# Expert selection in a scan kernel: eleven small VectorE operations spread over positions 30 to 35, the expert's load and first stage placed behind them

## The chip, the cores and the metric

One Trainium2 chip, one core. The metric is the device time of one execution in microseconds. The core has TensorE (matmuls, PE in the profile), VectorE (DVE), ScalarE (ACT), GpSimd (POOL) and SyncE (SP), which here issues nearly all DMAs.

## The reference

One transformer block on x of 4 x 1024 tokens x 256, all in float32: a modulated layer norm, a selective state space (Mamba) block, another modulated layer norm, and a feed-forward with one of eight experts, chosen per batch row of 1024 tokens by that row's last token.

```python
h = _layernorm(x) * (1 + ca) + sa
x = x + ga * attn(h)      # in_proj, causal conv of 4 taps, silu, x_proj, softplus(dt), scan over L with 16 states, gate, out_proj
h = _layernorm(x) * (1 + cb) + sb
last = h[:, -1, :]
logits = gelu(last @ Wp1 + bp1) @ Wp2 + bp2
sel = argmax(softmax(logits))                        # one expert of eight for each batch row
g = gelu(h @ W1[sel] + b1[sel])                      # "up"
out = ((g @ W2[sel]) + b2[sel]) @ Wo + bo            # "down", then Wo
x = x + gb * (h + 0.3 * out)
```

## The kernel before

**Tiling.** The 4096 tokens are cut into eight sections S = 0 to 7 of 512 tokens, two for each batch row b. A section runs its scan over 16 slots, one for each state n, and a slot over four positions p = 0 to 3, one for each 128 of the 512 inner channels. So a section has 64 positions, slot 7 is positions 28 to 31, slot 8 is 32 to 35. Every engine walks the same loop over slots and positions and asks tables which further steps stand at a position. The order of each engine is written out by these tables; engines are coupled by semaphores alone.

**The scan.** For slot i, GpSimd makes du * B in two products of 128 x 1024 (product, L558), at p = 0 and p = 2 of the slot before, into one of three buffers h. ScalarE makes exp(delta * A) (L676) one position ahead into one of two PSUM tiles pA. VectorE scans at each position (L938, 128 x 512). TensorE turns three quarters of the finished slot into PSUM tile pH at p = 0, 1, 2 of the next slot (turn, L1140), VectorE adds each, times C, to y at p = 1, 2, 3 (add_tile, L948: "the sum"). The last quarter is multiplied by C on GpSimd at p = 1 (scale_tile, L567: "z") and added up by TensorE (L1148). A product waits until the buffer's old slot has been turned three times: the first product for slot i waits for the last turn of slot i - 3.

**What runs beside it.** pre steps prepare the next section: at 28 to 39 the convolution as matmuls (conv0 to conv3, L1226), its copies on ScalarE (conv3_out at 40), silu_x and silu_g at 41; VectorE's statistics of the section after next at 35 and 36 (ln1, ln1b, L922) and ln2a, ln2b at 41 (L984, L990: layer norm on 128 x 256 tiles). Section 6 has none of ln1, ln1b, ln2a and ln2b at these positions, since there is no section 8. post steps run the second half of the block for pieces of 256 tokens, one each half section H = 2S + pos // 32. POST_POS has two tables, for even and odd H.

**Selection.** In the first half of sections 2, 4 and 6 (H = 4, 8, 12) the table has xhT 25, sel0 27, sel0_out 28, sel1 29 (TensorE: logits into bank pq), sel1_out 30, sel_exp 31, sel 31. On VectorE sel1_out at 30 is three operations (L1063 to L1067) and sel at 31 eight (L1071 to L1086), each waiting for the one before it by s_sch; between them ScalarE takes the exponential (sel_exp, L869). Numbered in order: c0 add the bias, c1 maximum, c2 subtract (TENSOR_SCALAR), c3 reciprocal of the sum, c4 multiply (TENSOR_SCALAR), c5 maximum, c6 compare (TENSOR_SCALAR), c7 SCALAR_TENSOR_TENSOR with iota8, c8 minimum, c9 add, c10 cast to an integer (sel_i). All work on one partition and eight numbers or one. At a position VectorE does the scan, then the sum, then pre steps, then post steps. For the last batch row the selection stands in TAIL, behind the loop.

**The load.** SyncE walks the positions too, ahead of the others as far as its waits let it. At position 31 of those sections it does load_expert: it waits for c10, reads sel_i, and issues w_1, b1_c (L482, L483, waited for by up0), w_2 and b2_c. Behind stand load_piece at 33 (yg_c, hx_c), fetches of b_bc and c_bc at 37 (and every 8 positions), and load_batch at 42.

**The first stage.** In the half section that follows (H = 5, 9, 13) the second table has up0 at 4, so position 36: up0 36, up0b 37, up0_out 38, up1 38, up1b 39, up1_out 40 (up on TensorE L1297, copies on ScalarE L824, both halves through bank pq), gelu at 41, down from 45. At a position TensorE does pre steps, post steps and then turns; ScalarE does the exponential, then pre, then post.

```python
                        pe.wait_ge(s_e1, 32 * (b + 1))
```

This wait in up0 (kk == 0) is for w_1 and b1_c.

Of the kernel before, what the change touches and what calls it, by code (L numbers as in the profile page):

```python
# [8 lines left out]
ALU = mybir.AluOpType  # L9
AX_X = mybir.AxisListType.X  # L10
# [4 lines left out]
DI, NS, R, KC = 512, 16, 128, 4  # L15
NE, F = 8, 512
EPS = 1e-5
KD, KI = D // P, DI // P
# [3 lines left out]
SLOTS = NSEC * NS  # L22
# [41 lines left out]
POST_POS = (  # L64
    dict(up0=0, up0b=1, up0_out=2, up1=2, up1b=3, up1_out=4, gelu=6, down=8, downa=9, downb=10, downc=11, down_out=12,
         eout=13, eoutb=14, fin=15, oproj=16, oproja=17, oprojb=18, oprojc=19, x1=20, x1_rs=21, xh=24, xhT=25, xhT_out=26,
         sel0=27, sel0_out=28, sel1=29, sel1_out=30, sel_exp=31, sel=31),
    dict(up0=4, up0b=5, up0_out=6, up1=6, up1b=7, up1_out=8, gelu=9, down=13, downa=14, downb=15, downc=16, down_out=17,
         eout=18, eoutb=19, fin=20, oproj=21, oproja=22, oprojb=23, oprojc=24, x1=25, x1_rs=26, xh=29, xhT=30, xhT_out=31),
)  # L70


EXTRA_POS = {(3, 0): dict(oproj=22, oproja=23, oprojb=24, oprojc=25, x1=27, x1_rs=28, xh=30, xhT=32, xhT_out=33),
# [21 lines left out]
CONV_STEPS = [f"conv{kk}{h}" for kk in range(KI) for h in ("", "b", "c")]  # L95
B_STEPS = ("up0", "up0b", "up0_out", "up1", "up1b", "up1_out", "gelu", "down", "downa", "downb", "downc", "down_out",
           "eout", "eoutb", "fin")
SEL_STEPS = ("sel0", "sel0_out", "sel1", "sel1_out", "sel_exp", "sel")


def tail_order():
# [19 lines left out]
def build(nc, x, norm_w, norm_b, in_proj_w, conv_w, conv_b, x_proj_w, dt_proj_w, dt_proj_b, A_log, D_param,  # L121
          out_proj_w, Wp1, bp1, Wp2, bp2, W1, b1, W2, b2, Wo, bo, c, wmod, out):
    ctx = ExitStack()
    with ctx:
# [175 lines left out]

        def post_steps(S, pos):
            H, table, pos2 = 2 * S + pos // 32, POST_POS[pos // 32], pos % 32
            a, b = H - 4, H - 5
            out_ = []
            if H % 4 == 1:
                out_ += [(s, (H // 4,)) for s in PREP_POS if PREP_POS[s] == pos2]
            if b >= 0:
                out_ += [(s, B_ORDER[b]) for s in B_STEPS if table[s] == pos2]
            if S == NSEC - 1:
                out_ += [(s, piece) for piece, at in EXTRA_POS.items() for s in at if at[s] == pos]  # L310
            if 0 <= a < len(B_ORDER) - 5:
                out_ += [(s, B_ORDER[a]) for s in A_STEPS + (SEL_STEPS if a % 4 == 0 else ()) if table[s] == pos2]
            return out_
# [51 lines left out]
        bcT = hn[:, :, :].rearrange("p j d -> p (j d)")[0:2 * NS, TL:2 * TL]  # L365

        AHEAD = 42

        def exp_place(i, dt):

# [6 lines left out]
        def _(sp):  # L377
# [123 lines left out]
            for S in range(NSEC):  # L501
                for pos in range(64):
                    H, pos2 = 2 * S + pos // 32, pos % 32
                    i = NS * S + pos // KI
                    if pos % 8 == 5:
                        if 2 <= (i + 3) // 2 < SLOTS // 2:
                            fetch_b((i + 3) // 2)
                        if (i + 1) // 2 < SLOTS // 2:
                            fetch_c((i + 1) // 2)
                    if pos == 9 and S > 0:  # L510
                        store_gated(S - 1)
                    if H >= 4 and pos2 == (11 if H % 4 == 0 else 1):
                        load_piece(B_ORDER[H - 4])
                    if S == NSEC - 1 and pos == 12:
                        load_last()
                    if H % 4 == 1 and pos2 == 10:
                        load_batch(H // 4)
                    if H >= 5 and pos2 == (17, 23)[H % 2]:
                        store(B_ORDER[H - 5])
                    if H >= 4 and H % 4 == 0 and pos2 == 31:  # L520
                        load_expert(H // 4 - 1)
                    for step, k in pre_steps(S, pos):
                        pre(step, k)
# [139 lines left out]
        def _(act):  # L663
# [223 lines left out]
            for i in range(SLOTS):  # L887
                for p in range(4):
                    scan_part(i, p)
                    for step, k in pre_steps(i // NS, 4 * (i % NS) + p):  # L890
                        pre(step, k)
                    for step, piece in post_steps(i // NS, 4 * (i % NS) + p):
                        post(step, piece, False)
            for i in (SLOTS, SLOTS + 1):
                for p in range(4):
                    scan_part(i, p)
# [4 lines left out]
        def _(dve):  # L901
# [57 lines left out]
                                        sres[:, S % 2, :, at], ALU.mult).then_inc(s_gt, 1)  # L959

            def scan_part(i, p):
                if i < SLOTS:
                    scan(i, p)
                j = i - 1
                if 0 <= j < SLOTS and p > 0:
                    add_tile(j, p - 1)
                for S in (i // NS - 1, i // NS):
                    for lt, (slot, at) in enumerate(((1, 1), (1, 2), (2, 0), (2, 1))):
                        if 0 <= S < NSEC and (i, p) == (NS * (S + 1) + slot, at):
                            gate(S, lt)  # L970
# [62 lines left out]
            def post(step, piece, tail):  # L1033
# [23 lines left out]
                if step == "fin":  # L1057
                    dve.wait_ge(s_eo, m + 1)
                    nc.vector.tensor_tensor(w.x1, w.x1, bk("eout")[:, :].rearrange("p (j d) -> p j d", j=JC), ALU.add  # L1059
                                            ).then_inc(s_fin, 1)  # L1060
                if step == "sel1_out":
                    dve.wait_ge(s_s1, b + 1)
                    nc.vector.tensor_tensor(sel[:, 0, :], bk("sel1")[0:1, 0:NE], bp2_r[:, :], ALU.add).then_inc(s_sch, 1)  # L1063
                    dve.wait_ge(s_sch, 10 * b + 1)
                    nc.vector.reduce_max(sel[:, 3, 1:2], sel[:, 0, :], AX_X).then_inc(s_sch, 1)
                    dve.wait_ge(s_sch, 10 * b + 2)
                    nc.vector.tensor_scalar(sel[:, 1, :], sel[:, 0, :], sel[:, 3, 1:2], None, ALU.subtract  # L1067
                                            ).then_inc(s_sch, 1)
                if step == "sel":
                    dve.wait_ge(s_se, b + 1)  # L1070
                    nc.vector.reciprocal(sel[:, 3, 2:3], sel[:, 3, 0:1]).then_inc(s_sch, 1)  # L1071
                    dve.wait_ge(s_sch, 10 * b + 4)
                    nc.vector.tensor_scalar(sel[:, 4, :], sel[:, 2, :], sel[:, 3, 2:3], None, ALU.mult).then_inc(s_sch, 1)
                    dve.wait_ge(s_sch, 10 * b + 5)
                    nc.vector.reduce_max(sel[:, 3, 3:4], sel[:, 4, :], AX_X).then_inc(s_sch, 1)
                    dve.wait_ge(s_sch, 10 * b + 6)
                    nc.vector.tensor_scalar(sel[:, 5, :], sel[:, 4, :], sel[:, 3, 3:4], None, ALU.is_ge).then_inc(s_sch, 1)
                    dve.wait_ge(s_sch, 10 * b + 7)
                    nc.vector.scalar_tensor_tensor(sel[:, 6, :], iota8[:, :], -float(NE), sel[:, 5, :], ALU.add, ALU.mult
                                                   ).then_inc(s_sch, 1)  # L1080
                    dve.wait_ge(s_sch, 10 * b + 8)
                    nc.vector.tensor_reduce(sel[:, 3, 4:5], sel[:, 6, :], AX_X, ALU.min).then_inc(s_sch, 1)
                    dve.wait_ge(s_sch, 10 * b + 9)
                    nc.vector.tensor_scalar(sel[:, 3, 5:6], sel[:, 3, 4:5], float(NE), None, ALU.add).then_inc(s_sch, 1)
                    dve.wait_ge(s_sch, 10 * b + 10)
                    nc.vector.tensor_copy(sel_i[:, :], sel[:, 3, 5:6]).then_inc(s_si, 1)  # L1086

            def modulation():

# [343 lines left out]
```

## Time and profile before

| | |
|---|---|
| median of 3 runs | 1208.62 us (1204.94 to 1213.3) |
| the profiled execution's own time | 1211.13 us |
| its span, first to last instruction | 1209.3 us |
| mean granted TensorE clock | 0.895 of full speed |
| operations of a selection on VectorE | 11, four times (sections 2, 4, 6 and the tail) |

The profile is of one execution. Busy shares are means over the span. A time line lists instructions of one engine with start and duration in us; equal ones in a row are merged with their count, and the time in brackets is the engine's idle time before it and what released it. A duration holds whatever the instruction waits for inside itself; the next instruction of the engine can start somewhat before the end shown. Section 2 runs from about 328 to 465 us, section 4 from 598 to 741, section 6 from 874 to 1015.

### The profile page before, as it was taken

The numbers are of one execution on the slowest core, as the hardware profiler recorded it, in microseconds if no ns is written. First come the engines' busy times: TensorE is split into PE (matmuls) and PEld (weight loads), VectorE is DVE, ScalarE is ACT, GpSimd is POOL, SyncE is SP. The second block draws the span as 40 slices with busy tenths as digits, with TensorE's granted clock in tenths as the row PEclk, the third lists the DMA queues.
The fourth block names the chain that finished last, engine by engine and source line by source line (L and its number), as shares of the span: only waits on it lengthen the run. The fifth ranks groups of instructions, "written<-read, shape, count | busy, mean of one in ns | idle before, by whom it ended". The sixth has DMA issues, their size and how long they took to land.

```text
span 1209.3 us, 13986 instructions
## 1 busy us (share of the span) xinstructions
PE 931.2 (77%) x4280; PEld 625.3 (52%) x4280; DVE 1034.1 (86%) x1306; ACT 703.3 (58%) x1148; POOL 940.6 (78%) x578
## 2 busy tenths in 40 slices
PE   4857874887578786997789696897789696777778
PEld 1334433543454465654665465654565455655666
DVE  2588998999899989998999989999889879999720
ACT  1535575556655676567666577467766476457342
POOL 5078979997999599796989599797989679789200
PEclk8977987898799898998799798998899898889799
DMA  5012210320132402231032402230122412411011
GB/s 147 25 61 90 81 37 30 101 79 24 44 124 73 140 33 70 88 105 46 31 114 92 139 33 70 88 105 24 53 105 70 132 40 70 157 70 35 1 44 35
DMA packets 64827, 87.79 MB, mean 73 GB/s; under 512 B 15722, under 2 KB 52590, under 8 KB 63726
## 3 DMA queue, kind: packets, MB, share of 16 engines
q1 hardware_dynamic: 61570, 86.89, 22.0%
q8 instruction: 35, 0.57, 0.2%
q10 hardware_dynamic: 3184, 0.02, 0.2%
q14 instruction: 38, 0.31, 0.1%
HBM read 70.80 MB, written 16.09 MB: 72 GB/s over the span
## 4 chain that ended last, share of the span: by engine, by line
PE 29%; DVE 18%; POOL 17%; issue 14%; ACT 4%; DVEq 0%; POOLq 0%; ACTq 0%
POOL h L558 8%; DVE h L938 6%; DVE y L948 5%; PE pH L1140 5%; PE pp L1226 4%; PE pq L1310 4%; POOL z L567 3%; PE pq L1297 3%; POOL delta L600 2%; PE pp L1213 2%; PE pp L1244 2%; DVE hm L984 2%; PE pY L1148 2%; PE pA L1297 1%; POOL du L604 1%
## 5 line engine op out<-in xcount | busy, mean ns | idle before, releaser
L558 POOL TENSOR_TENSOR h<-du,b_bc 128x1024 f32<-128x1024 f32 x256 | 604.6, 2375 | 110.1 <-PE pH L1140 68.4
L676 ACT ACTIVATE pA<-delta,A_c 128x512 f32<-128x512 f32 x484 | 332.0, 691 | 259.5 <-DVE h L938 257.9
L1140 PE MATMUL pH<-ident,h 128*128 128x128 f32 x1536 | 257.9, 299 | 112.8 <-DVE y L948 83.4
L938 DVE TENSOR_TENSOR_SCAN h<-pA,carry,h 128x512 f32<-128x512 f32 x244 | 306.8, 1271 | 15.9 <-ACT pA L676 15.7
L938 DVE TENSOR_TENSOR_SCAN h<-pA,h 128x512 f32<-128x512 f32 x240 | 288.0, 1212 | 36.0 <-ACT pA L676 32.0
L948 DVE SCALAR_TENSOR_TENSOR y<-pH,C_t,y 128x512 f32<-128x512 f32 x384 | 280.0, 729 | 24.5 <-PE pH L1140 23.9
L1140 PEld LDWEIGHTS pH<-ident,h 128*128 128x128 f32 x1536 | 197.2, 153 | 194.6 <-DVE y L948 123.6
L567 POOL TENSOR_TENSOR z<-h,c_bc 128x512 f32<-128x512 f32 x128 | 169.3, 1322 | 12.6 <-DVE h L938 12.6
L1213 PE MATMUL pp<-hnT,w_in 128*128 128x512 f32 x248 | 126.2, 607 | 7.2 <-ACT hnT L725 3.7
L1148 PE MATMUL pY<-ident,z 128*128 128x128 f32 x512 | 86.7, 297 | 44.3 <-POOL z L567 44.2
L1226 PE MATMUL pp<-xpre,diag_w 128*128 128x512 f32 x224 | 115.0, 628 | 0.0
L1148 PEld LDWEIGHTS pY<-ident,z 128*128 128x128 f32 x512 | 67.5, 153 | 83.0 <-POOL z L567 58.0
L1244 PE MATMUL pp<-xs,w_x 128*128 128x512 f32 (+1 forms) x120 | 70.3, 729 | 21.6 <-ACT xs L768 21.6
L1297 PE MATMUL pq<-h2T,w 128*128 128x256 f32 x192 | 54.4, 409 | 11.3 <-issue 6.2
L1310 PE MATMUL pq<-g,w 128*128 128x256 f32 x192 | 56.5, 424 | 2.2 <-ACT g L829 2.2
L1226 PEld LDWEIGHTS pp<-xpre,diag_w 128*128 128x128 f32 x224 | 40.0, 203 | 25.0 <-issue 25.0
L1213 PEld LDWEIGHTS pp<-hnT,w_in 128*128 128x128 f32 x248 | 40.7, 194 | 23.1 <-issue 13.1
L1297 PEld LDWEIGHTS pq<-h2T,w 128*128 128x128 f32 x192 | 36.9, 205 | 28.7 <-issue 10.4
L1244 PEld LDWEIGHTS pp<-xs,w_x 128*128 128x128 f32 (+1 forms) x120 | 21.9, 199 | 55.8 <-issue 54.2
L1352 PE MATMUL pq<-w_out,yg_c 128*128 128x256 f32 x176 | 46.2, 391 | 3.7 <-DVE x L1059 3.7
L1310 PEld LDWEIGHTS pq<-g,w 128*128 128x128 f32 x192 | 36.6, 208 | 17.8 <-issue 10.8
L582 POOL TENSOR_TENSOR rs_p<-mv_p,eps_c 128x4 f32<-128x4 f32 x8 | 6.7, 841 | 48.2 <-DVE mv_p L927 48.2
(214 smaller groups left out, 1265.0 us busy)
## 6 DMA issues: line engine op xcount, KB each, us to landing
b_bc<-brow_d SPq DMA_DIRECT2D x64, 512.0 KB, 3.6
c_bc<-crow_d SPq DMA_DIRECT2D x64, 128.0 KB, 4.0
yg_d<-yg_s SPq DMA_DIRECT2D x7, 1024.0 KB, 4.2
yg_c<-yg_d SPq DMA_DIRECT2D x12, 512.0 KB, 5.6
w<-in_L_ffn_W SPq DMA_DIRECT2D x8, 512.0 KB, 4.0
x_t<-in_L_attn_x SPq DMA_DIRECT2D x7, 512.0 KB, 4.4
hx_d<-x_t SPq DMA_DIRECT2D x7, 512.0 KB, 2.9
hx_c<-hx_d SPq DMA_DIRECT2D x12, 256.0 KB, 5.7
```

The lines of the kernel that those rows point to most:

```text
L558: gp.tensor_tensor(h[:, i % HB, two, :], du[:, S % 2, two, :], b_bc[:, i // 2 % 2, i % 2:i % 2 + 1, :].to_broadcast((P, 2, TL)), ALU.mult) ...
L567: gp.tensor_tensor(z[:, j % ZB, :, :], h[:, j % HB, :, LA * P:], c_bc[:, j // 2 % 2, j % 2:j % 2 + 1, :].to_broadcast((P, KI, P)), ALU.mul ...
L676: nc.scalar.activation(exp_place(i, dt), delta[:, S % 2, dt, :], ACT.Exp, scale=A_c[:, dt, n:n + 1]).then_inc(s_dA, 1)
L938: nc.vector.tensor_tensor_scan(h[:, i % HB, dt, :], exp_place(i, dt), h[:, i % HB, dt, :], first, ALU.mult, ALU.add).then_inc(s_scan, 1)
L948: nc.vector.scalar_tensor_tensor(y[:, S % 2, lt, :], pH[(NV * j + lt) % 2][:, :], C_t[:, S % 2, lt, n:n + 1], y[:, S % 2, lt, :], ALU.mult ...
L1140: last = nc.tensor.transpose(pH[(NV * j + lt) % 2][:, dt * P:(dt + 1) * P], h[:, j % HB, dt, lt * P:(lt + 1) * P], ident[:, :])
L1148: last = nc.tensor.matmul(pY[:, dt * P:(dt + 1) * P], z[:, j % ZB, dt, :], ident[:, :], start=False, stop=(j % NS == NS - 1), is_transpose ...
L1213: last = nc.tensor.matmul(bank_of(k, name)[:, :], w_in[:, kd, part + kk * P:part + (kk + 1) * P], hnT[:, kd, :], start=(kd == 0), stop=(kd ...
L1226: last = nc.tensor.matmul(bank_of(k, name)[:, :], diag_w[:, kk, tap, :], xpre[:, kk, tap:tap + TL], start=(tap == 0), stop=(tap == KC - 1))
L1244: last = nc.tensor.matmul(bank_of(k, name)[0:rows, :], w_x[:, kk, cols], xs[:, kk, :], start=(kk == 0), stop=(kk == KI - 1))
L1297: last = nc.tensor.matmul(bk(step[:3])[:, (kk % 2) * CH:(kk % 2 + 1) * CH], w_1[:, kd, kk * P:(kk + 1) * P], w.h2T[:, kd, :], start=(kd == ...
L1310: last = nc.tensor.matmul(bk("down")[:, kd * CH:(kd + 1) * CH], w_2[:, kk, kd * P:(kd + 1) * P], w.g[:, kk, :], start=(kk == 0), stop=(kk ...
```

## The change

The eleven operations are put into a function select(c, ...), one operation a call, with the same waits and results as before. In sections 2, 4 and 6 SEL_OPS places them inside scan_part: at each position some stand between the scan and the sum (part 0) and some behind the sum (part 1): c0 and c1 at 30, c2 at 31, c3 at 32, c4 and c5 at 33, c6 and c7 at 34, c8, c9 and c10 at 35. At 32, where there is no sum, c3 follows the scan. sel_exp moves from 31 to 32 on ScalarE. load_expert moves on SyncE from 31 to 35, behind load_piece at 33. In the half section that follows, NEXT_POS replaces the table: up0 and up0b both at 38, up0_out and up1 at 39, up1b at 40, up1_out at 41; all other steps keep their places. The tail keeps its order.

```diff
-         sel0=27, sel0_out=28, sel1=29, sel1_out=30, sel_exp=31, sel=31),
+         sel0=27, sel0_out=28, sel1=29),
...
+NEXT_POS = dict(POST_POS[1], up0=6, up0b=6, up0_out=7, up1=7, up1b=8, up1_out=9)
...
-SEL_STEPS = ("sel0", "sel0_out", "sel1", "sel1_out", "sel_exp", "sel")
+SEL_STEPS = ("sel0", "sel0_out", "sel1")
+
+SEL_OPS = {(30, 0): (0,), (30, 1): (1,), (31, 0): (2,), (32, 1): (3,), (33, 0): (4,), (33, 1): (5,), (34, 0): (6,),
+           (34, 1): (7,), (35, 0): (8,), (35, 1): (9, 10)}
...
         def post_steps(S, pos):
             H, table, pos2 = 2 * S + pos // 32, POST_POS[pos // 32], pos % 32
+            if H % 4 == 1:
+                table = NEXT_POS
...
+        def selecting(S):
+            return S % 2 == 0 and S >= 2
...
-                    if H >= 4 and H % 4 == 0 and pos2 == 31:
+                    if H >= 5 and H % 4 == 1 and pos2 == 3:
                         load_expert(H // 4 - 1)
...
                     scan_part(i, p)
...
+                    if selecting(S) and pos == 32:
+                        post("sel_exp", (S // 2 - 1, 3), False)
...
             def scan_part(i, p):
+                S, pos = i // NS, KI * (i % NS) + p
+                ops = [SEL_OPS.get((pos, part), ()) if selecting(S) and i < SLOTS else () for part in range(2)]
                 if i < SLOTS:
                     scan(i, p)
+                for c in ops[0]:
+                    select(c, S // 2 - 1, pq)
                 j = i - 1
                 if 0 <= j < SLOTS and p > 0:
                     add_tile(j, p - 1)
+                for c in ops[1]:
+                    select(c, S // 2 - 1, pq)
...
-                if step == "sel1_out":
+                if step in ("sel1_out", "sel"):
+                    for c in range(3) if step == "sel1_out" else range(3, 11):
+                        select(c, b, bk("sel1"))
+
+            def select(c, b, bank_):
+
+                if c == 0:
                     dve.wait_ge(s_s1, b + 1)
...
+                elif c == 3:
                     dve.wait_ge(s_se, b + 1)
...
+                else:
+                    dve.wait_ge(s_sch, 10 * b + c)
```

## Rows read from the trace of the kernel before

**Rows 1.** The page, busy time, share of the span and instructions of each engine.

```profile
PE 931.2 (77%) x4280; PEld 625.3 (52%) x4280; DVE 1034.1 (86%) x1306; ACT 703.3 (58%) x1148; POOL 940.6 (78%) x578
```

**Rows 2.** Time line of VectorE, section 4 (start us, us, engine, line, operation).

```profile
657.47 1.21 DVE L938 TENSOR_TENSOR_SCAN h<-pA,h 128x512 f32<-128x512 f32 x1
658.60 0.73 DVE L948 SCALAR_TENSOR_TENSOR y<-pH,C_t,y 128x512 f32<-128x512 f32 x1
659.24 0.14 DVE L1063 TENSOR_TENSOR sel<-pq,bp_r 1x8 f32<-1x8 f32 x1
...
659.60 1.34 DVE L1067 TENSOR_SCALAR sel<-sel 1x8 f32<-1x8 f32 x1
...
662.81 0.44 DVE L1073 TENSOR_SCALAR sel<-sel 1x8 f32<-1x8 f32 x1
...
663.47 1.00 DVE L1077 TENSOR_SCALAR sel<-sel 1x8 f32<-1x8 f32 x1
664.51 2.26 DVE L1079 SCALAR_TENSOR_TENSOR sel<-iota,sel 1x8 f32<-1x8 f32 x1
...
667.16 0.14 DVE L1086 CAST sel_i<-sel 1x1 int32<-1x1 f32 x1
...
674.35 1.21 DVE L938 TENSOR_TENSOR_SCAN h<-pA,h 128x512 f32<-128x512 f32 x1
```

**Rows 3.** Time line of GpSimd, section 4; idle time before it in brackets.

```profile
658.57 4.67 POOL L558 TENSOR_TENSOR h<-du,b_bc 128x1024 f32<-128x1024 f32 x2
663.18 1.28 POOL L567 TENSOR_TENSOR z<-h,c_bc 128x512 f32<-128x512 f32 x1
664.41 2.34 POOL L558 TENSOR_TENSOR h<-du,b_bc 128x1024 f32<-128x1024 f32 x1
671.53 2.35 POOL L558 TENSOR_TENSOR h<-du,b_bc 128x1024 f32<-128x1024 f32 x1 [4.78 <-PE pH L1140]
```

**Rows 4.** Time line of VectorE, section 2.

```profile
381.88 1.21 DVE L938 TENSOR_TENSOR_SCAN h<-pA,h 128x512 f32<-128x512 f32 x1
...
384.01 3.37 DVE L1067 TENSOR_SCALAR sel<-sel 1x8 f32<-1x8 f32 x1
...
390.10 2.08 DVE L1077 TENSOR_SCALAR sel<-sel 1x8 f32<-1x8 f32 x1
```

**Rows 5.** Time line of GpSimd, section 2.

```profile
382.70 4.67 POOL L558 TENSOR_TENSOR h<-du,b_bc 128x1024 f32<-128x1024 f32 x2
```

**Rows 6.** Time line of TensorE, section 4.

```profile
658.10 2.74 PE L1226 MATMUL pp<-xpre,diag_w 128*128 128x512 f32 x6
...
670.28 1.11 PE L1140 MATMUL pH<-ident,h 128*128 128x128 f32 x4 [5.35 <-DVE y L948]
671.19 4.92 PE L1226 MATMUL pp<-xpre,diag_w 128*128 128x512 f32 x6
```

**Rows 7.** Busy time by windows, section 4; the value behind (x3) is the granted clock.

```profile
671.00:677.00 6.00, 6.00 (x14) 3.02 (x13) 5.96 (x14) 2.36 (x5) 3.78 (x3) 0.62 0.95 297
```

**Rows 8.** Time line of GpSimd, section 4, slots 9 and 10.

```profile
683.16 2.36 POOL L558 TENSOR_TENSOR h<-du,b_bc 128x1024 f32<-128x1024 f32 x1 [2.77 <-issue]
...
686.70 4.86 POOL L558 TENSOR_TENSOR h<-du,b_bc 128x1024 f32<-128x1024 f32 x2
```

**Rows 9.** Time line of VectorE, section 4, position 41.

```profile
688.02 4.61 DVE L984 SCALAR_TENSOR_TENSOR hm<-x_t,mv_p,pre_row 128x256 f32<-128x256 f32 x4
```

**Rows 10.** Time line of SyncE's queue, section 4.

```profile
668.64 0.40 SPq L483 DMA_DIRECT2D b_c<-in_L_ffn_b  x1
```

**Rows 11.** The line that loads b1_c, all four times.

```profile
DMA to landing us min/median/max: 3.8/3.9/4.4
```

**Rows 12.** Time line of VectorE, section 6.

```profile
933.17 1.21 DVE L938 TENSOR_TENSOR_SCAN h<-pA,h 128x512 f32<-128x512 f32 x1
```

**Rows 13.** Time line of GpSimd, section 6.

```profile
959.25 2.36 POOL L558 TENSOR_TENSOR h<-du,b_bc 128x1024 f32<-128x1024 f32 x1 [6.13 <-PE pH L1140]
```

**Rows 14.** DMA issues by line from 392 to 412: KB each, us to landing.

```profile
b_bc<-brow_d SPq DMA_DIRECT2D x1, 512.0 KB, 7.2
```

More of the change, by code:

```diff
@@ L891, in _ @@
                         pre(step, k)
-                    for step, piece in post_steps(i // NS, 4 * (i % NS) + p):
+                    S, pos = i // NS, 4 * (i % NS) + p
+                    for step, piece in post_steps(S, pos):
                         post(step, piece, False)
+                    if selecting(S) and pos == 32:
+                        post("sel_exp", (S // 2 - 1, 3), False)
             for i in (SLOTS, SLOTS + 1):
@@ L1060, in post @@
                                             ).then_inc(s_fin, 1)
-                if step == "sel1_out":
-                    dve.wait_ge(s_s1, b + 1)
[L1063 to L1068, printed above, removed]
@@ L1069, in post @@
-                if step == "sel":
-                    dve.wait_ge(s_se, b + 1)
[L1071 to L1086, printed above, removed]
@@ new lines, in post @@
+                if step in ("sel1_out", "sel"):
[3 more added lines that the diff above has]
+                if c == 0:
+                    dve.wait_ge(s_s1, b + 1)
+                elif c == 3:
+                    dve.wait_ge(s_se, b + 1)
+                else:
+                    dve.wait_ge(s_sch, 10 * b + c)
+                if c == 0:
+                    last = nc.vector.tensor_tensor(sel[:, 0, :], bank_[0:1, 0:NE], bp2_r[:, :], ALU.add)
+                if c == 1:
+                    last = nc.vector.reduce_max(sel[:, 3, 1:2], sel[:, 0, :], AX_X)
+                if c == 2:
+                    last = nc.vector.tensor_scalar(sel[:, 1, :], sel[:, 0, :], sel[:, 3, 1:2], None, ALU.subtract)
+                if c == 3:
+                    last = nc.vector.reciprocal(sel[:, 3, 2:3], sel[:, 3, 0:1])
+                if c == 4:
+                    last = nc.vector.tensor_scalar(sel[:, 4, :], sel[:, 2, :], sel[:, 3, 2:3], None, ALU.mult)
+                if c == 5:
+                    last = nc.vector.reduce_max(sel[:, 3, 3:4], sel[:, 4, :], AX_X)
+                if c == 6:
+                    last = nc.vector.tensor_scalar(sel[:, 5, :], sel[:, 4, :], sel[:, 3, 3:4], None, ALU.is_ge)
+                if c == 7:
+                    last = nc.vector.scalar_tensor_tensor(sel[:, 6, :], iota8[:, :], -float(NE), sel[:, 5, :], ALU.add,
+                                                          ALU.mult)
+                if c == 8:
+                    last = nc.vector.tensor_reduce(sel[:, 3, 4:5], sel[:, 6, :], AX_X, ALU.min)
+                if c == 9:
+                    last = nc.vector.tensor_scalar(sel[:, 3, 5:6], sel[:, 3, 4:5], float(NE), None, ALU.add)
+                if c == 10:
+                    last = nc.vector.tensor_copy(sel_i[:, :], sel[:, 3, 5:6])
+                last.then_inc(s_si if c == 10 else s_sch, 1)
```

## The prediction

> **What bounds the kernel now.** I read the page first, then the time lines of each engine around a selection, then the issue and landing times of the expert's load. VectorE is the busiest engine, 1034.1 of 1209.3 us [rows 1]. It takes its work in order, so in the loop whatever it does between two scans moves the end, unless it would have waited there anyway. A section is 64 positions; a position is one scan and, in three of four, one sum. The time line shows a scan starting 1.13 us before what follows it (657.47 to 658.60) and a sum 0.64 us (658.60 to 659.24) [rows 2]. The loop holds three selections, in sections 2, 4 and 6; the fourth runs behind the loop, by the unchanged TAIL.
>
> Selection is eleven operations on eight numbers or one, c0 to c10. Undisturbed, one costs about 0.18 us (659.24 to 659.60 for two), 2.0 us for all eleven. In section 4 the first three take 659.24 to 660.86, and the other eight, behind scan and sum of position 31 (660.86 + 1.13 + 0.64 = 662.63), last to 667.30: 6.2 us [rows 2]. The 4.2 us above 2.0 are waiting inside instructions. L1067 (c2) lasts 1.34 us and ends with GpSimd's product (658.57 + 2.33 = 660.90); L1073 (c4) 0.44, to the end of the next product; L1077 (c6) 1.00, to that of z (664.4); L1079 (c7) 2.26, with the product from 664.41 to 666.75 [rows 2, 3]. So such an operation, even on eight numbers, waits until GpSimd's running operation is over. In section 2 c2 missed the seam between two products (385.03) and lasted 3.37 us, to the end of the second; c6 took 2.08 [rows 4, 5].
>
> The second half of the price is on TensorE. VectorE's long block leaves it without work for 5.35 us; behind that six matmuls of L1226 take 4.92 us, against 2.74 for six before it [rows 6]. The clock granted from 671 to 677 is 0.62, mostly the lower of its two levels, 1.2 and 2.4 GHz [rows 7]. TensorE then reaches the third turn of slot 8 (position 38) late; that turn releases GpSimd's next product, at 683.16 [rows 8].
>
> That turn decides what follows. The product of 683.16 is followed by z and two more products, from 686.70 to 691.56 [rows 8]. VectorE's ln2a, ready at 688.02, lasts 4.61 us, because it is held through these two [rows 9]. What moves the turn moves the end; what VectorE gains beyond that it loses again in ln2a.
>
> **The change, part by part.** No operation is added or removed; the eleven cost 2.0 us per selection either way. What can change is how long c2, c4, c6 (TENSOR_SCALAR on eight) and c7 (SCALAR_TENSOR_TENSOR) wait for GpSimd, TensorE's pause, and whether the expert's weights are there in time.
>
> Section 4 by hand, from scan 30 at 657.47. VectorE: scan 30, c0, sum, c1, scan 31: 1.13 + 0.18 + 0.64 + 0.18 + 1.13 gives 660.73. c2 waits for the seam at 660.90: 0.2. Sum, scan 32, c3, scan 33: 664.1. c3 needs ScalarE's exponential, which has from 661 to 662.7. c4 waits for the end of z at 664.41: 0.3. Sum, c5, scan 34: 666.6. The product of 664.41 ends at 666.75, so c6 waits 0.2. Behind it the turns of slot 7 are done, since the sum of position 33 releases the last of them, and the next product starts at once (before, GpSimd was idle here for 4.78 us [rows 3]). c7 waits for it, to 669.3: 1.7. Scan 35, c8, sum, c9, c10: 671.8, which I call T. The waits are 2.4 us instead of 4.2. Before, the same point of the order (ahead of position 35's statistics, 0.66 us before scan 36 at 674.35 [rows 2]) was 673.7: VectorE is 1.9 us early.
>
> Then the load. Before, b1_c was issued 1.34 us behind c10 (667.30 to 668.64) [rows 2, 10] and landed 3.8 to 4.4 us later, 3.9 in the median [rows 11]. The same behind T gives T + 5.3. TensorE without its pause can reach up0 of position 38 at about T + 3.7: from scan 35's end (670.7) four convolution steps at the warm pace (0.43 for each of the matmuls counted in [rows 6], two to a step: 0.86 each), then z and two turns of about 0.44 each. So it waits some 1.6 us. That wait is new. Queued behind it on TensorE are up0b, the third turn of slot 8, conv3c and up1; VectorE's sum of position 39 and GpSimd's product wait for that turn. up0 and up0b take 0.86 each, the turn 0.44, handing over 0.2: T + 7.7 = 679.5. Before, its product started at 683.16 [rows 8]. Gain of section 4: 3.6 us, rounded down to 3.5.
>
> When is that turn due? VectorE reaches sum 39 at T + 7.5 (statistics 0.66, scan 36 1.13, statistics 1.04, twice scan and sum 1.77, scan 39 1.13), so in sections 2 and 4 its own stall is 0.2 us. Section 6 has no statistics; the due time is T + 5.8 and the stall 1.9 us. up1_out goes behind the silus of position 41, out of the way of the exponentials that scan 41 needs; what that gives lies ahead of ln2a and inside the turn's account.
>
> Section 6 has scan 30 at 933.17 and, so far as the selection goes, the pattern of section 4: T = 947.5, the turn at 955.2, where GpSimd's product started at 959.25 [rows 12, 13]: 3.9 us, the smaller cover included. Section 2 is less lucky. Its pair of products starts 0.82 us behind scan 30 (381.88 to 382.70) instead of 1.10 [rows 4, 5], so c2 comes at 385.14, 0.1 us behind the start of the second product, and waits 2.2 us; c4 waits 0.5; c6 meets the start of the next and waits 0 or 2.2. T is 396.2 or 398.4, the gain 3.7 or 1.5; I take 2.0, near the lower, since its c2 before shows such a seam missed. Sum: 2.0 + 3.5 + 3.9 = 9.4 us, with waits of 4.4 + 2.4 + 2.4 = 9.2 us.
>
> Bounds of the waits. All at nothing would give 9 us more. From the other side: each of the twelve operations can meet GpSimd at any moment. The mean remainder over two products of 2.33 and a z of 1.24 is 1.05 us; with one seam in six lost, as in the six waits read above, it is 1.4: 17 us in all. That is 7.8 us above my sum and leaves a gain of 1.6.
>
> The Trainium skill, "SBUF — State Buffer", section "Who interferes with whom", calls the port pair of VectorE and GpSimd an exclusive lock, held for a whole instruction, that tensor_scalar in its two-port mode and operations with two SBUF inputs need. By that rule, with which c2, c6 and c7 agree, spreading takes no contending operation away, and the sum would have only TensorE's part for certain.
>
> **SyncE's queue.** The load moves behind the piece's two transfers of position 33, which need not wait for c10 any more; behind it stand the fetches of 37 and the batch load of 42. Before, b_bc landed 7.2 us after its issue in this burst [rows 14]. Issued at about T + 2.6 it lands at T + 9.8, and the product that reads it starts at about T + 13.7 (turn at 7.7, two products, z). I cost this at nothing, under a cover of 4 us; beyond it each microsecond of lateness would be GpSimd's.
>
> **The forecast.** The profiled execution took 1211.1 us for a span of 1209.3; the median of the runs is 1208.6, 0.2% less. 1211.1 - 9.4 = 1201.7 by its own time, 1199.2 by the median. I take the middle, 1200.5 us.
>
> **Rivals.**
> - As many waits as before. Spread operations meet GpSimd each time anew, where the old block let it run dry (4.78 us) and so ran its last operations free. For: section 2's c2 falls 0.1 us on the wrong side. Against: the hand timing of sections 4 and 6, and TensorE's pause is gone in any case. Gain 0 to 4 us: 1207.
> - The expert's weights come late; this is the other side. Place: up0 at 38. If b1_c lands as late as that b_bc, 7.2 us instead of 3.9, the turn is 3.3 us later in each of three sections: 9.9 us. TensorE then stands for about 5 us, as long as the pause of [rows 6], and up0, up0b and the turn run at the low clock, some 1.3 us more each: 3.9. Net -9.4 + 9.9 + 3.9 = +4.4: 1213. It decides from a landing 3.1 us later than before. Against: w_1 and b1_c go first after a quiet stretch, as before.
> - The seams fall well. Waits near nothing, and T and the weights earlier by as much: gain 12 to 17 us, 1195.
>
> **How the numbers follow.** Forecast (gain 4 to 12) 0.49; as many waits 0.23; late weights 0.06; seams well 0.22. About 1% (12 us) is what a measurement of this kernel can tell from no change. Faster by over 1%, under 1196.5, is the last rival: 0.22. Slower by over 1%, over 1220.7, takes weights later still: 0.03. Within: 0.75. The range leaves out the best seams and the late weights: 1192 to 1209.
>
> **What would show it.** In the profile after: (1) c2, c4, c6 and c7 one by one, each ending with a GpSimd operation, with 7 to 10 us of waits in the three sections together; (2) L1226 behind position 33 at the warm pace, and GpSimd without the gap of 4.8 us; (3) TensorE idle some 1.6 us ahead of the first L1297, waiting for the load; (4) section 6's sum of position 39 waiting about 2 us; (5) the product behind the turn at T + 7.8. Wrong if the waits add up to 14 us or more, if a gap over 3 us stands before up0, or if ln2a grows by more than 1 us in sections 2 and 4.

## The result and the profile after

The changed kernel takes 1202.6 us in the median of 5 runs (1197.4 to 1204.3), the kernel before beside it 1211.0; the ratio is 0.9925, 95% interval 0.9907 to 0.9944. That is 9 us or 0.75% less: within 1% by the bound of the prediction. Differences between kernels are taken from these ratios throughout (1% is 12 us); the medians beside them can give up to 2 us more or less. In the profiled executions the span goes from 1209.3 to 1202.5 us. In this part and the next, the line numbers are those of the kernel named.

The page of the changed kernel; busy times are those of before to 1.1 us or less [rows 1], so what changed is waiting:

```profile
span 1202.5 us, 13986 instructions
...
PE 930.7 (77%) x4280; PEld 625.0 (52%) x4280; DVE 1033.0 (86%) x1306; ACT 703.0 (58%) x1148; POOL 940.5 (78%) x578
```

VectorE's time line in section 4, the changed kernel: c2, c4, c6, c7 and c10, then the sum of position 39 and the first two of ln2a's four operations.

```profile
663.51 0.42 DVE L1097 TENSOR_SCALAR sel<-sel 1x8 f32<-1x8 f32 x1
...
666.82 0.66 DVE L1101 TENSOR_SCALAR sel<-sel 1x8 f32<-1x8 f32 x1
...
669.26 0.53 DVE L1105 TENSOR_SCALAR sel<-sel 1x8 f32<-1x8 f32 x1
...
670.38 1.72 DVE L1107 SCALAR_TENSOR_TENSOR sel<-iota,sel 1x8 f32<-1x8 f32 x1
...
674.03 0.14 DVE L1114 CAST sel_i<-sel 1x1 int32<-1x1 f32 x1
...
683.38 0.75 DVE L961 SCALAR_TENSOR_TENSOR y<-pH,C_t,y 128x512 f32<-128x512 f32 x1 [1.69 <-PE pH L1169]
...
687.51 4.66 DVE L1003 SCALAR_TENSOR_TENSOR hm<-x_t,mv_p,pre_row 128x256 f32<-128x256 f32 x2
```

Here the forecast's pattern came true: c2, c4, c6 and c7 lie apart and wait 0.2, 0.5, 0.3 and 1.6 us, 2.6 together, forecast 2.4 (before, 4.2 [rows 2]). Less the undisturbed 0.2 us (0.15 for c7), that is how all such waits are counted below. But the sum of position 39 stands 1.69 us for the turn. TensorE in the same section, and GpSimd's product behind the turn:

```profile
668.68 2.74 PE L1255 MATMUL pp<-xpre,diag_w 128*128 128x512 f32 x6
...
679.53 3.37 PE L1326 MATMUL pq<-h2T,w 128*128 128x256 f32 x8 [2.58 <-DMA b_c<-in_L_ffn_b]
682.75 0.60 PE L1169 MATMUL pH<-ident,h 128*128 128x128 f32 x4
```

```profile
683.48 2.36 POOL L568 TENSOR_TENSOR h<-du,b_bc 128x1024 f32<-128x1024 f32 x1 [2.67 <-issue]
```

The six matmuls of L1255 (L1226 before) are at 2.74 us, not 4.92 [rows 6]: TensorE's pause is gone here, as forecast. The new wait for b1_c is 2.58 us, and behind it the eight matmuls of up0 and up0b take 3.37 us, at the low clock; I had taken 1.72 at the warm pace. The product starts 9.3 us after c10 (674.17), forecast 7.8.

Sections 2 and 6 went another way. VectorE and GpSimd in section 2, then VectorE's c4 in section 6:

```profile
383.55 0.14 DVE L1095 TENSOR_REDUCE sel<-sel 1x1 f32<-1x8 f32 x1
383.62 1.20 DVE L951 TENSOR_TENSOR_SCAN h<-pA,h 128x512 f32<-128x512 f32 x1
384.75 5.97 DVE L1097 TENSOR_SCALAR sel<-sel 1x8 f32<-1x8 f32 x1
```

```profile
382.46 4.72 POOL L568 TENSOR_TENSOR h<-du,b_bc 128x1024 f32<-128x1024 f32 x2
387.08 1.32 POOL L577 TENSOR_TENSOR z<-h,c_bc 128x512 f32<-128x512 f32 x1
388.30 2.40 POOL L568 TENSOR_TENSOR h<-du,b_bc 128x1024 f32<-128x1024 f32 x1
395.76 2.35 POOL L568 TENSOR_TENSOR h<-du,b_bc 128x1024 f32<-128x1024 f32 x1 [5.06 <-PE pH L1169]
```

```profile
939.06 2.97 DVE L1101 TENSOR_SCALAR sel<-sel 1x8 f32<-1x8 f32 x1
```

c2 of section 2 waits 5.8 us, past three seams, until GpSimd has nothing to do; c4 of section 6 waits 2.8. With them the twelve waits make 7.4 + 2.6 + 4.6 = 14.6 us, against 14.1 before, where I had forecast 9.2. From the start of scan 28 to that of scan 48, sections 2, 4 and 6 took 54.4, 54.3 and 53.8 us before and take 56.8, 53.2 and 48.2 now: one loses 2.4, one gains 1.0, one gains 5.6. The forecast was a gain of 2.0, 3.5 and 3.9. Scan 44 opens slot 11, where the terms of the forecast end; up to there the three are 2.4 us longer, 2.7 shorter and 2.5 shorter, 2.8 us gained in all. Slot 11 itself is 1.6 us longer in section 4 and 3.0 shorter in section 6.

### The profile page after: what moved, and what is told of

The parts are those of the page before. It is cut to its first block, busy times and chain, and to the rows that moved or that the text cites. A ratio compares the mean times of both kernels' runs of the same rounds, so it can differ in the third digit from the quotient of the medians.

```text
span 1202.5 us, 13986 instructions
## 1 busy us (share of the span) xinstructions
PE 930.7 (77%) x4280; PEld 625.0 (52%) x4280; DVE 1033.0 (86%) x1306; ACT 703.0 (58%) x1148; POOL 940.5 (78%) x578
## 4 chain that ended last, share of the span: by engine, by line
PE 32%; DVE 22%; POOL 19%; issue 18%; ACT 6%; DMA 1%; ACTq 1%; DVEq 0%; SPq 0%; POOLq 0%
POOL h L568 8%; DVE h L951 7%; DVE y L961 6%; PE pH L1169 5%; PE pq L1339 4%; POOL z L577 3%; PE pq L1326 3%; PE pp L1273 3%; DVE hm L1003 3%; POOL delta L610 3%; PE pp L1242 2%; PE pp L1255 2%; PE pY L1177 2%; POOL du L614 1%; PE pA L1326 1%
## 5 line engine op out<-in xcount | busy, mean ns | idle before, releaser
L1255 PE MATMUL pp<-xpre,diag_w 128*128 128x512 f32 x224 | 111.5, 611 | 0.0
L1273 PE MATMUL pp<-xs,w_x 128*128 128x512 f32 (+1 forms) x120 | 70.8, 734 | 21.9 <-ACT xs L778 21.9
L1326 PE MATMUL pq<-h2T,w 128*128 128x256 f32 x192 | 57.2, 432 | 17.8 <-DMA b_c<-in_L_ffn_b 6.3
L1273 PEld LDWEIGHTS pp<-xs,w_x 128*128 128x128 f32 (+1 forms) x120 | 21.7, 197 | 56.3 <-issue 54.5
L1255 PEld LDWEIGHTS pp<-xpre,diag_w 128*128 128x128 f32 x224 | 38.6, 197 | 23.2 <-issue 23.2
L592 POOL TENSOR_TENSOR rs_p<-mv_p,eps_c 128x4 f32<-128x4 f32 x8 | 6.7, 840 | 48.2 <-DVE mv_p L940 48.2
```

The lines of the kernel that those rows point to most:

```text
L1255: last = nc.tensor.matmul(bank_of(k, name)[:, :], diag_w[:, kk, tap, :], xpre[:, kk, tap:tap + TL], start=(tap == 0), stop=(tap == KC - 1))
L1273: last = nc.tensor.matmul(bank_of(k, name)[0:rows, :], w_x[:, kk, cols], xs[:, kk, :], start=(kk == 0), stop=(kk == KI - 1))
L1326: last = nc.tensor.matmul(bk(step[:3])[:, (kk % 2) * CH:(kk % 2 + 1) * CH], w_1[:, kd, kk * P:(kk + 1) * P], w.h2T[:, kd, :], start=(kd == ...
```

## The experiments

**The new places of the first stage alone, and the spread selection without them.**

```diff
 # e1_up_later, against the kernel before
+            if H % 4 == 1:
+                table = NEXT_POS
 # e2_spread_up_at_36, against the changed kernel
             if H % 4 == 1:
-                table = NEXT_POS
+                table = POST_POS[1]
```

> The kernel before with the new places of the first stage alone (up0 and up0b at 38, up1_out at 41), selection and load as before. Theory 1 (the gain comes from spreading: TensorE's pause of about 5 us shortened and the operations' own issue hidden between scans): this alone changes little, 0 to 2 us faster, since its pauses before L1226 stay at 5.35 us and c2 to c10 keep their 6 to 7.5 us. Rival 1 (the gain of the change is mostly this part: up1_out out of the way of scan 41's exponential, which cost 1.3 us in each of three sections, and less on TensorE at 36 and 37): 4 to 8 us faster.

> The changed kernel with the first stage back at its old places (up0 at 36). Selection and load stay at 30 to 35 and 35. Theory 1 with the load wait as found (TensorE idle 2.7, 2.6 and 1.0 us before up0 at 38): at 36 up0 is reached about 3 us sooner while the weights come at the same time, so the wait grows to some 5 us and sums 37 and 38 wait too: 3 to 8 us slower than the changed kernel, near the kernel before. Rival (the wait is hidden wherever it stands): same as the changed kernel, 0.9925 of before.

Measured: e1 0.996 (0.9945 to 0.9976), 4.8 us faster than before; e2 1.0094 (1.0066 to 1.0122), 11 us slower than before and 20 slower than the changed kernel. Of e1, scans 40 and 41 of section 4 in one row: scan 41 had waited 1.29 us for its exponential and now waits for nothing, the 0.27 us are scan 40's. Of e2, TensorE's first up0 and VectorE's first sum behind it in section 4:

```profile
678.55 2.41 DVE L943 TENSOR_TENSOR_SCAN h<-pA,h 128x512 f32<-128x512 f32 x2 [0.27 <-ACT pA L681]
```

```profile
680.63 2.04 PE L1326 MATMUL pq<-h2T,w 128*128 128x256 f32 x4 [8.23 <-DMA b_c<-in_L_ffn_b]
```

```profile
684.42 0.75 DVE L961 SCALAR_TENSOR_TENSOR y<-pH,C_t,y 128x512 f32<-128x512 f32 x1 [5.29 <-PE pH L1169]
```

So the table alone gives 4.8 us, about half of what the whole change gives, more than theory 1 had (0 to 2 us) and inside the rival's 4 to 8. TensorE's pauses of 5.35 us are still there in e1. The other part, the spread selection with its late load, is by itself a loss: at 36, TensorE stands 8.2 us for b1_c in section 4 (6.0 and 8.3 in sections 2 and 6) and VectorE 5.3 for the turn behind it. e2 keeps spreading and late load together, so it puts no price on spreading by itself. I had expected e2 3 to 8 us above the changed kernel, not 20, and theory 1 was wrong in both sizes: with the load this late, spreading needs the new table.

**The lock waits taken out.** Selection's rows of eight numbers go to the free columns of the PSUM bank the logits are in. up0, which writes that bank, now waits for c10 (s_si) and not for c0 alone.

```diff
 # e3_block_no_lock from the kernel before, e4_spread_no_lock from the changed one
+        def selp(bank_, r):
+            return bank_[0:1, 256 + r * NE:256 + (r + 1) * NE]
...
-  sel[:, r, :]                      (r = 0, 1, 2, 4, 5, 6, everywhere)
+  selp(bank, r)
-                            pe.wait_ge(s_sch, 10 * b + 1)
+                            pe.wait_ge(s_si, b + 1)
```

> The kernel before, with selection's rows of eight numbers in PSUM instead of SBUF, so that c2, c4, c6 and c7 have at most one SBUF input and do not share a port with GpSimd. The order is untouched. If the waits inside these operations (14.1 us in the three sections before) are for GpSimd's port: c2, c4, c6 and c7 last under 0.3 us each, TensorE's pause shrinks from 5.35 to under 3 us, and the time falls by 14 to 20 us (0.983 to 0.989). If the waits have another cause (semaphores, a slow operation on one partition): durations and time as before.

> The changed kernel with the same rows in PSUM. If spreading's gain is that of the hidden issue (about 0.12 us for each of 33 operations, 4 us) and of TensorE's pause: 14 to 20 us faster than the changed kernel and 2 to 5 us faster than the block without lock waits. If spreading only moved lock waits about, it is no faster than the block without them, and with the wait for the load (6.3 us on TensorE in the changed kernel) it may be slower by up to 3 us.

Measured: e3 0.9835 (0.9817 to 0.9853), 1191.7 us; e4 0.9811 (0.9787 to 0.9836), 1188.3 us. VectorE's c2, c4, c6 and c7 in section 4 of e3, GpSimd beside them, and TensorE's turn that had come after 5.35 us of pause:

```profile
655.83 0.22 DVE L1070 TENSOR_SCALAR pq<-pq,sel 1x8 f32<-1x8 f32 x1
...
657.92 0.22 DVE L1076 TENSOR_SCALAR pq<-pq,sel 1x8 f32<-1x8 f32 x1
...
658.37 0.22 DVE L1080 TENSOR_SCALAR pq<-pq,sel 1x8 f32<-1x8 f32 x1
658.62 0.16 DVE L1082 SCALAR_TENSOR_TENSOR pq<-iota,pq 1x8 f32<-1x8 f32 x1
```

```profile
654.78 4.70 POOL L561 TENSOR_TENSOR h<-du,b_bc 128x1024 f32<-128x1024 f32 x2
```

```profile
662.29 0.66 PE L1143 MATMUL pH<-ident,h 128*128 128x128 f32 x4 [2.20 <-DVE y L951]
662.79 2.74 PE L1229 MATMUL pp<-xpre,diag_w 128*128 128x512 f32 x6
```

c2, c4 and c6 last 0.22 us and c7 0.16, with GpSimd's products running beside them (654.78 to 659.4). The kernel before has the other half of the proof in its fourth selection, behind the loop: GpSimd does nothing there, and the same operations with their rows in SBUF last 0.22 us (c2, c4, c6) and 0.15 (c7) too. This is its c6:

```profile
1157.32 0.22 DVE L1077 TENSOR_SCALAR sel<-sel 1x8 f32<-1x8 f32 x1
```

So it takes both, rows in SBUF and a busy GpSimd: the 14.1 us were waits for what the two engines share, and the pause, now 2.20 us, was in the main their consequence. Taking them out of the old order gives 20 us, twice what the change gives, as e3's expectation had it at its upper end. It also puts a price on spreading: slots 7 and 8 together take 17.4 us as a block (e3: 10.3 + 7.1) and 16.4 spread (e4: 8.5 + 7.9), in sections 2 and 4 alike. As a whole e4 is 2.9 us under e3 and 13.8 under the changed kernel, close to what was expected (2 to 5, 14 to 20); the intervals of e3 and e4 overlap.

**The load wait taken out, and put where it hurts less.**

```diff
 # e5_no_load_wait, against the changed kernel
-                    if H >= 5 and H % 4 == 1 and pos2 == 3:
+                    if H >= 4 and H % 4 == 0 and pos2 == 31:
                         load_expert(H // 4 - 1)
...
-                sp.wait_ge(s_si, b + 1)
-                e = sp.value_load(sel_i[0:1, 0:1], min_val=0, max_val=NE - 1)
+                if b == NB - 1:
+                    sp.wait_ge(s_si, b + 1)
+                e = 0
 # e9_up_at_39, against the changed kernel
-NEXT_POS = dict(POST_POS[1], up0=6, up0b=6, up0_out=7, up1=7, up1b=8, up1_out=9)
+NEXT_POS = dict(POST_POS[1], up0=7, up0b=7, up0_out=8, up1=8, up1b=8, up1_out=9)
 # e10_no_load_up_at_36, against e5: table = POST_POS[1] again
```

> The changed kernel, but SyncE loads expert 0 always and, in the three sections of the loop, at position 31 without waiting for c10. It leaves out the choice of the expert (the selection is still computed), so that the weights are there before up0. Theory 1: TensorE idles 2.7, 2.6 and 1.0 us before up0 in the changed kernel, and VectorE's sum of position 39 waits 2.1, 1.7 and 1.9 us for the turn behind it; with the load early both are gone, the third turn of slot 8 comes about 2 us sooner in each section: 4 to 7 us faster than the changed kernel (0.987 to 0.990 of before). Rival (the wait is hidden, since GpSimd and the held ln2a set the pace): within 2 us of the changed kernel.

> The changed kernel with up0 and up0b at 39 instead of 38, up0_out, up1 and up1b at 40, up1_out at 41 as it is. The turn that sum 39 and GpSimd's product wait for (third turn of slot 8, at 38) now stands ahead of up0, so the load wait of 2.6 us falls into position 39, which has no turn. If the load wait is what keeps the changed kernel 11 us above the one without it: the turn comes about 2 us sooner in each section and the time falls by 4 to 8 us (0.986 to 0.989 of before). If the difference came from the lock waits (14.6 us against 7.9 in the kernel without load wait, by the fall of the seams) and not from the load: within 2 us of the changed kernel, unless its lock waits change too, which the trace shows.

> The kernel without load wait (expert 0 loaded at position 31; the choice of the expert is left out) with the first stage at its old places, up0 at 36. It separates the two uses of the new table. If the new places matter beyond the load, as they did alone (1 us in each section, by up1_out out of the way of scan 41): 2 to 5 us slower than with up0 at 38 without load wait. If they serve the load alone: the same within 1.5 us.

Measured: e5 0.9829 (0.9808 to 0.9851); e9 0.9856 (0.9839 to 0.9872), 1194.2 us; e10 0.9855 (0.9834 to 0.9876). TensorE in section 4 of e9 around the turn and up0, and VectorE's only idle time there from position 30 to 41:

```profile
673.39 0.66 PE L1169 MATMUL pH<-ident,h 128*128 128x128 f32 x4 [1.90 <-DVE y L961]
673.88 1.02 PE L1255 MATMUL pp<-xpre,diag_w 128*128 128x512 f32 x2
674.75 1.89 PE L1326 MATMUL pq<-h2T,w 128*128 128x256 f32 x8
```

```profile
680.47 0.75 DVE L961 SCALAR_TENSOR_TENSOR y<-pH,C_t,y 128x512 f32<-128x512 f32 x1 [1.12 <-PE pH L1169]
```

e9 is the cleanest pair: its selection, load and lock waits in sections 2 and 4 are those of the changed kernel (7.4 and 2.6 us), the steps of the first stage stand one position later, and the time falls by 8.4 us, a little more than expected. Not all of that is the load wait, for in section 6 the lock waits fell from 4.6 to 2.6 us too. From scan 28 to scan 48, section 4 takes 53.2 in the changed kernel, 49.0 in e9 and 48.9 in e5, all with 2.6 us of lock waits; section 2 takes 56.8 and 53.8 (e9). In section 4, 1.6 us of this difference lie in slot 11, behind all that the load touches (9.2 us in the changed kernel, 7.5 in e9 and e5). So the load wait at 38 costs 3.0 us in section 2 and 2.6 in section 4, where I had put 0.2: nothing covers it. In section 6, 3.5 us up to slot 11 less the 2.0 of lock waits leave about 1.5. e5's gain of 11.6 us on the changed kernel is more than the 4 to 7 expected and more than its load wait; its lock waits fell well too (7.8 us instead of 14.6). In e10 they came to 9.7 (section 2 waits 2.2 and 1.9 at c2 and c6); its section 4, with waits equal to e5's, takes 48.9 us like e5's. So once the weights are early and the pause is short, the new places bring nothing in section 4; that the 1 us a section that they gave in e1 came from the same tightness on TensorE fits this, but is not shown. The totals of e5 and e10 don't settle it further; their intervals overlap.

**Where a request falls.**

```diff
 # e7_c2_behind_sum, against the changed kernel
-SEL_OPS = {(30, 0): (0,), (30, 1): (1,), (31, 0): (2,), (32, 1): (3,), ...
+SEL_OPS = {(30, 0): (0,), (30, 1): (1,), (31, 1): (2,), (32, 1): (3,), ...
```

> The changed kernel with c2 behind the sum of position 31 instead of before it, 0.65 us later. Nothing else moves. If what a lock wait costs hangs on where the request falls against GpSimd's operations: section 2's c2, which waited 5.8 us (past three seams) and began 0.06 us before a seam, changes by more than 2 us, most likely to under 2.4, and sections 4 and 6, whose c2 waited 0.2, wait up to 2.3 us; together the time moves by -4 to +4 us. If the wait of section 2 is not one of phase (something else in that section): it stays near 5.8 less 0.65 us, and the time within 1 us.

Measured: 0.997 (0.9957 to 0.9982), 5 us slower than the changed kernel, a little outside the forecast. VectorE's c2 in section 4, GpSimd under it, then the same two in section 2:

```profile
660.48 5.61 DVE L1097 TENSOR_SCALAR sel<-sel 1x8 f32<-1x8 f32 x1
```

```profile
657.89 4.66 POOL L568 TENSOR_TENSOR h<-du,b_bc 128x1024 f32<-128x1024 f32 x2
662.52 1.26 POOL L577 TENSOR_TENSOR z<-h,c_bc 128x512 f32<-128x512 f32 x1
663.74 2.33 POOL L568 TENSOR_TENSOR h<-du,b_bc 128x1024 f32<-128x1024 f32 x1
670.48 2.35 POOL L568 TENSOR_TENSOR h<-du,b_bc 128x1024 f32<-128x1024 f32 x1 [4.41 <-PE pH L1169]
```

```profile
387.46 2.10 DVE L1097 TENSOR_SCALAR sel<-sel 1x8 f32<-1x8 f32 x1
```

```profile
384.87 4.67 POOL L568 TENSOR_TENSOR h<-du,b_bc 128x1024 f32<-128x1024 f32 x2
```

Moved by 0.65 us, c2 waits 5.4 us in sections 4 and 6, where it had waited 0.2 and 2.3 at most were expected, and 1.9 in section 2, where it had waited 5.8. The twelve waits are 18.7 us. So the 5.8 us were not a property of section 2, and a shift of 0.65 us can change one wait by 5. But where the request falls does not settle it alone: in all three sections c2 now begins 0.27 to 0.29 us behind the start of the second product of a pair, 2.0 us ahead of the seam, and it is let in at that seam in section 2, but in sections 4 and 6 only when GpSimd has run out of work.

**What is left, and the best versions.**

```diff
 # e6_compact_no_lock, against e4
+           ... (33, 0): (4,), (33, 1): (5,), (34, 0): (6, 7), (34, 1): (8, 9, 10)}
-                    if H >= 5 and H % 4 == 1 and pos2 == 3:
+                    if H >= 5 and H % 4 == 1 and pos2 == 2:
                         load_expert(H // 4 - 1)
 # e8_block_no_lock_up_later: e3 with NEXT_POS as in e1
 # e11_no_lock_up_at_39: e4 with NEXT_POS as in e9;  e12_compact_no_lock_39: e6 with it
```

> The spread selection with its rows in PSUM, packed by one position (c6 and c7 behind scan 34, c8 to c10 behind its sum) and the load at 34. c10 comes 1.8 us sooner against the scans, c6 to c10 pay about 0.1 us more each for waiting on one another. If the load wait costs its length: TensorE's wait before up0 falls from 2.4 to about 0.7 us, and the time is 3 to 5 us under the spread kernel without locks (near 0.978). If the wait is hidden: the same, 0.981, or 0.5 us slower.

> The block at 30 and 31 with its rows in PSUM, the load at 31, and the first stage at its new places (up0 and up0b at 38, up1_out at 41). Nobody waits for the load here. Against the block without locks, the new places give 0.8 to 1.5 us in each section as they did alone (4.8 us in e1): 0.979 to 0.981 of before. Against the spread kernel without locks it tells what spreading itself is worth with locks and table equal: theory 1 says 1 us of hidden issue in each section less the load wait of 2.4 us, so about even (within 3 us of 0.981); if spreading is worth its whole hidden issue and pause, the block is 4 us or more slower than the spread one.

> Both cures together: the spread selection with its rows in PSUM (no lock waits) and up0, up0b at 39 (the load wait out of the turn's way). If the two costs are separate and the path stays VectorE's: the lock waits of e9 (10.9 us, read in its trace) go too, 1194.2 - 10.9 = 1183, ratio 0.975 to 0.979. If they overlap (ln2a or the silus set the pace once either is gone): not under the better of the two, 0.981.

> The packed selection in PSUM (load at 34) with up0 and up0b at 39. Its load wait before up0 was under 1 us already, so the later place should give nothing: within 2 us of e6 (0.979), and within 2 us of e11. If the later place has a price of its own (up1_out of both halves close to the silus of 41), it shows here: more than 2 us slower than e6.

| | ratio to before, 95% interval | median us, before beside it |
|---|---|---|
| changed kernel | 0.9925 (0.9907 to 0.9944) | 1202.6, 1211.0 |
| e3 block, no lock | 0.9835 (0.9817 to 0.9853) | 1191.7, 1210.1 |
| e8 e3, first stage later | 0.9814 (0.9801 to 0.9828) | 1189.3, 1211.0 |
| e4 spread, no lock | 0.9811 (0.9787 to 0.9836) | 1188.3, 1210.1 |
| e6 packed, load at 34 | 0.9791 (0.9764 to 0.9819) | 1186.0, 1211.0 |
| e11 e4, up0 at 39 | 0.979 (0.9775 to 0.9804) | 1183.5, 1209.3 |
| e12 e6, up0 at 39 | 0.9788 (0.977 to 0.9806) | 1183.0, 1209.3 |

e4 had TensorE wait 2.5, 2.3 and 2.5 us for the load; the first row is its section 4, the second the same place in e6, with 0.57 us:

```profile
669.65 1.96 PE L1329 MATMUL pq<-h2T,w 128*128 128x256 f32 x8 [2.29 <-DMA b_c<-in_L_ffn_b]
```

```profile
664.19 1.97 PE L1329 MATMUL pq<-h2T,w 128*128 128x256 f32 x8 [0.57 <-DMA b_c<-in_L_ffn_b]
```

The expectation of e11 misread e9's lock waits: they are 12.6 us (7.4 + 2.6 + 2.6), not 10.9, so e9's 1194.2 less all of them would be 1181.6; 1183.5 was measured, so the two costs hardly overlap. e6, e11 and e12 can't be told apart; each beats both the kernel before and the changed one by over 10 us. e12 within 2 us of e6 was expected; e6 is 2.4 us under e4 where 3 to 5 were, and the intervals of the two overlap. e8 is 2.5 us under e3, the least that was expected, with intervals that overlap as well. e8 and e4 are even: with locks gone, the block's dearer row of operations would weigh as much as the spread one's load wait. e12 is 26 us (2.1%) faster than the kernel before, with the same eleven operations.

## Why the prediction came out as it did

The time was inside the range (1200.5 forecast, 1202.6 measured, range 1192 to 1209), and the sign was right. That the gain of 9.4 us came out so near was in good part luck: in the profiled executions, the stretch that the sum prices (sections 2, 4 and 6 up to scan 44) gained 2.8 us, of 6.8 in the whole span. Several steps behind the number were mis-sized.

- **Lock waits, forecast 9.2 us: wrong, 14.6 measured.** The "wrong if 14 us or more" of the prediction is met. Section 4 was hand-timed well (2.4, 2.6). The failing step is that a missed seam was given one more product and no more (2.2 us for c2 in section 2): that c2 lost three seams in a row and waited 5.8, and c4 of section 6 waited 2.8 where the pattern of section 4 had 0.3. The rival "as many waits as before" was right on the waits (14.6 for 14.1), and the 2.8 us up to scan 44 lie in its gain of 0 to 4 us; the measured 9 do not.
- **The load wait, forecast 1.6 us on TensorE and 0.2 on VectorE in sections 2 and 4: the worst sized term.** b1_c came at c10 + 5.3 in sections 4 and 6, as forecast (3.7 to 4.3 us landing). But in sections 2 and 4 TensorE was there earlier (at c10 + 2.8, forecast 3.7). It waited 2.7, 2.6 and 1.0 us, and after the first two of these ran up0 and up0b at the low clock (3.56 and 3.37 us for eight matmuls, granted clock 0.53 and 0.57; 1.97 us at 1.00 in section 6). VectorE's sum of position 39 then waited 2.1, 1.7 and 1.9 us; only the 1.9 of section 6 was forecast. e9 shows the cost: 3.0 and 2.6 us in sections 2 and 4. The "late weights" rival had the mechanism, clock included, with no later landing needed.
- **"The eleven cost 2.0 us per selection either way": wrong.** Without lock waits (e4) the spread ones add 0.05 to 0.12 us each to VectorE's order, and 0.17 only c9, with c10 waiting right behind it: 1.0 us for the eleven (in section 2 of the changed kernel c1 starts at 383.55 and the scan behind it at 383.62). e3 and e4 differ by the same 1.0 us per section.
- **The new places of the first stage: in no term of the sum, 4.8 us alone.** The prediction left what up1_out gives inside the turn's account; e1 shows what the table gives the kernel before. In the changed kernel it can't be added to the other terms, as e2 shows.
- **TensorE's pause: right in section 4** (gone), wrong elsewhere: 4.6 us are left in section 2 and 3.6 in section 6, behind the long lock waits.
- **The turn decides: right.** Counted from scan 30, the product behind the turn started 2.4 us later in section 2 and 2.7 and 2.5 us sooner in sections 4 and 6, just as much as scan 44. It stood at c10 + 9.7, 9.3 and 7.8 us (forecast 7.8), and ln2a took back what VectorE had in hand (5.45 us against 4.61 [rows 9] in section 4, 5.47 against 4.61 in section 2).
- **Not in the sum at all: the clock at positions 43 to 47.** The eight matmuls of L1244 (L1273 after) in section 6, before and after, make 2.1 of the 3.0 us by which slot 11 is shorter there (9.2 for 12.2 us); in section 4 four later ones of that line are dearer than before (3.16 for 1.91), and slot 11 is 1.6 us longer. The granted clock over the eight is 0.63 before and 1.00 after. Slot 11 of section 6 takes 11.5 us or more in ten of the fourteen kernels, 9.2 in the changed kernel and e4, and lies between in e7 and e11; no experiment shows that the change has a part in it:

```profile
968.23 5.80 PE L1244 MATMUL pp<-xs,w_x 128*128 128x512 f32 x8 [3.32 <-ACT xs L768]
```

```profile
964.26 3.67 PE L1273 MATMUL pp<-xs,w_x 128*128 128x512 f32 x8 [3.17 <-ACT xs L778]
```

```profile
700.31 3.16 PE L1273 MATMUL pp<-xs,w_x 128*32 128x512 f32 x4
```

- **SyncE's queue at nothing: right.** No product waits for b_bc in these sections.

Add up the changes of sections 2, 4 and 6 to scan 48: +2.4 - 1.0 - 5.6 = -4.2 of the -6.8 us in the span, 1.4 of them from slot 11. Of the rest, 1.7 us lie in the first 28 positions of section 5 (55.2 us before, 53.6 after), which the change does not touch; the remainder are smaller shifts. The experiments did not separate them.

## What to carry to other kernels

A tiny VectorE operation beside a busy GpSimd costs what GpSimd is doing, not what it computes: before spreading such operations out, look whether their operands can lie in PSUM, so that they don't need the shared port at all (20 us here, against 9 for spreading with a new table). When a chain is stretched to hide it, its last result comes later against everything: move the first user behind the next thing that others wait for, not merely later (8.4 us for one position, some 2 of them from a lock wait that fell better). And a wait that a sum calls nearly hidden on an in-order engine should be priced with what the clock does to the matmuls behind it.

## What the runs showed of the hardware

- **A missed seam.** In the eight kernels with rows in SBUF, 56 requests of c2, c4, c6 and c7 met a GpSimd operation that was followed at once by another. 48 were let in at the seam. 8 were not, and seven of these waited until GpSimd had nothing more to do, five of them past a further seam: 5.8 us in section 2 of the changed kernel, e2 and e9, 5.4 twice in e7; the eighth got in at the next seam (e10, 2.2 us). All four requests that came 0.02 to 0.06 us ahead of the seam missed it. The other four came 0.6 to 2 us ahead, and three of these at the same offset as a request that was let in: in the changed kernel 0.64 and 0.65 us behind z's start (0.5 and 2.8 us of wait), in e7 0.28 us behind a product's start against 0.27 and 0.29 (1.9 against 5.4 and 5.4). What else decides stays open.
- **The same operation with rows in PSUM** was never held: 0.20 to 0.22 us for TENSOR_SCALAR in all of e3, e4, e6, e8, e11 and e12. The Trainium skill, "SBUF — State Buffer", section "Who interferes with whom", lets a VectorE operation with at most one SBUF input outside the two-port modes go free of GpSimd; the 14.1 us that disappear in e3 are its number here. The same section has whoever issues first hold the pair for the whole instruction, by which a request would wait for the operation that is running; 48 of the 56 requests agree, 8 waited beyond it, and for these the measurement decides.
- **A short stall can be enough for the clock.** Behind 2.58 us of waiting for the load TensorE ran eight matmuls in 3.37 us; behind 0.96 us in section 6 the same eight took 1.97. In e4 they took 3.58, 1.96 and 1.97 behind 2.53, 2.29 and 2.46 us, and behind the same 2.20 us in e3 six matmuls of L1229 took 4.44 us in section 2 and 2.74 in section 4. So the length of the one stall does not settle at which level the next matmuls run; which of the two came was not predictable from these rows.
